# An adaptive-layernorm transformer layer on eight cores: the first norm by single tiles, two more buffers for mod weights, two loads moved

**Trace summary.** The page is one execution under the profiler, slowest core; times in us unless marked ns, Lnnn a source line. Parts: engine busy times, 40 slices in busy tenths (PEclk is TensorE's granted clock), DMA queues, the critical chain, the costliest instruction groups (busy, mean ns, idle before and its releaser), DMA issues.

```text
span 2601.2 us, 43050 instructions; the slowest of 8 cores (2591.7 to 2601.2 us)
## 1 busy us (share of the span) xinstructions
PE 2376.1 (91%) x17336; PEld 1326.0 (51%) x17616; DVE 605.5 (23%) x1344; ACT 515.1 (20%) x864; POOL 138.8 (5%) x261
## 2 busy tenths in 40 slices
PE   0256999999999999879899999999999999999999
PEld 0234667776667766624344444444444444444444
DVE  3433343333333333313600101001010100000000
ACT  1421333333333333413400000000000000000000
POOL 0011000000000000100000000000000000000000
PEclk8567999999999999989899999999999999999999
DMA  9767434355333453694154344344434438554520
GB/s 235 180 113 144 74 74 74 73 98 97 77 74 72 85 99 64 102 203 138 53 97 81 68 78 81 73 90 81 80 68 80 81 72 155 122 118 103 119 73 33
DMA packets 62447, 252.57 MB, mean 97 GB/s; under 512 B 7984, under 2 KB 8496, under 8 KB 47920
## 3 DMA queue, kind: packets, MB, share of 16 engines
q0 software_dynamic: 37008, 184.76, 40.0%
q1 hardware_dynamic: 25248, 65.03, 8.3%
HBM read 405.15 MB, written 16.78 MB: 162 GB/s over the span
## 4 chain that ended last, share of the span: by engine, by line
PE 87%; DMA 7%; DVE 3%; issue 2%; ACT 1%; SPq 0%; DVEq 0%; POOL 0%; ACTq 0%; POOLq 0%
PE PS L843 33%; PE PS L859 17%; PE PS L560 12%; PE PS L574 9%; PE PS L821 3%; DMA ARENA<-xtok 3%; PE PS L741 3%; PE PS L770 2%; PE PS L733 2%; DMA ARENA<-wmod 2%; DMA ARENA<-xoT 2%; ACT ARENA L887 1%; PE PS L633 1%; PE PS L654 1%; PE PS L587 1%
## 5 line engine op out<-in xcount | busy, mean ns | idle before, releaser
L843 PE MATMUL PS<-ARENA 128*128 128x512 bf16 x4014 | 885.2, 381 | 13.1 <-ACT ARENA L953 8.8
L843 PEld LDWEIGHTS PS<-ARENA 128*128 128x128 bf16 x4096 | 401.8, 98 | 496.3 <-issue 16.4
L859 PE MATMUL PS<-ARENA 128*128 128x512 bf16 x2007 | 440.0, 379 | 2.2
L560 PE MATMUL PS<-ARENA 128*128 128x512 bf16 x1380 | 329.5, 379 | 6.6
L859 PEld LDWEIGHTS PS<-ARENA 128*128 128x128 bf16 x2048 | 200.4, 98 | 241.6
L937 ACT ACTIVATE ARENA<-PS 128x512 bf16<-128x512 f32 x352 | 209.8, 596 | 459.6 <-PE PS L741 258.5
L1248 DVE TENSOR_TENSOR ARENA<-ARENA,PS 128x512 bf16<-128x512 bf16 x128 | 88.0, 688 | 780.6 <-ACT ARENA L987 780.6
L574 PE MATMUL PS<-ARENA 128*128 128x128 bf16 x4096 | 256.5, 219 | 4.9 <-issue 4.6
L574 PEld LDWEIGHTS PS<-ARENA 128*128 128x128 bf16 x4096 | 235.6, 98 | 11.7 <-issue 7.9
L987 ACT ACTIVATE ARENA<-PS 128x512 bf16<-128x512 f32 x128 | 76.3, 597 | 789.3 <-PE PS L843 757.3
L560 PEld LDWEIGHTS PS<-ARENA 128*128 128x128 bf16 x1440 | 133.1, 98 | 140.4 <-issue 7.7
(11 more groups left out here) (106 smaller groups left out, 1280.5 us busy)
## 6 DMA issues: line engine op xcount, KB each, us to landing
ARENA<-wu POOLq DMA_DIRECT2D x64, 1024.0 KB, 7.8
ARENA<-wmod POOLq DMA_DIRECT2D x96, 512.0 KB, 11.6
ARENA<-wl POOLq DMA_DIRECT2D x32, 1024.0 KB, 9.0
ARENA<-wqkv POOLq DMA_DIRECT2D x48, 512.0 KB, 10.5
ARENA<-xtok SPq DMA_DIRECT2D x16, 1024.0 KB, 14.5
ARENA<-ARENA SPq DMA_DIRECT2D x96, 128.0 KB, 2.3
ARENA<-wo POOLq DMA_DIRECT2D x16, 512.0 KB, 27.4
ARENA<-xoT SPq DMA_DIRECT2D x32, 256.0 KB, 3.5
```

What stands on the lines that cost most here:

```text
L560: mm = e.matmul(bank(F_BANK[t]), wqkv_sb[:, n % 2, part, dc, :], hT[:, dc, i * 512:(i + 1) * 512], start=(dc == 0), stop=(dc == NDC - 1))
L843: mm = e.matmul(bank(2 * (k % 4) + proj), wu_sb[:, hc % 3, proj, dc, :], h2[:, hf, dc, :], start=(dc == 0), stop=(dc == NDC - 1))
L859: mm = e.matmul(bank((2 * dc + hf) % 8), wl_sb[u % 8][:, hl, :], act_at(part * 32 + hl)[:, hf * 512:(hf + 1) * 512], start=(part == 0 and ...
```

**Starting point.**

| | before |
|---|---|
| time, median of 3 (lowest to highest) | 2601.92 us (2601.32 to 2602.91) |
| profiled execution: its own time | 2602.71 us |
| its span on the slowest core (core 6) | 2601.2 us |
| spans of the 8 cores | 2591.7 to 2601.2 us |
| busy share of the span: PE, DVE, ACT, POOL | 91%, 23%, 20%, 5% |

**Reference program.**

```python
mod = (_silu(c) @ wmod).reshape(4, 6, 1, -1)       # six vectors of 2048 per batch element
sa, ca, ga, sb, cb, gb = (mod[:, i] for i in range(6))
ga = (2 * (ga >= 0) - 1) * jnp.maximum(jnp.abs(ga), 0.25)
gb = (2 * (gb >= 0) - 1) * jnp.maximum(jnp.abs(gb), 0.25)
h = _layernorm(x, axis=-1) * (1 + ca) + sa         # x: (4, 2048, 2048) float32; the "first norm"
x = x + ga * attention(h, Wq, Wk, Wv, Wg, Wo)      # 16 heads of 128, rope, three gated branches
h = _layernorm(x, axis=-1) * (1 + cb) + sb
x = x + gb * ffn(h, w_gating, w_linear)            # hidden size 8192, gelu gate
```

**Patch.**

1. Statistics, rstd, normalisation, transposes and copies go tile by tile. Four chunks of one tile share a PSUM bank, and a copy writes four chunks of hT, 128 tokens each. ACT copies out a tile after it has normalised the next one; DVE copies it out after the statistics of the next one.
2. Mod weights have eight buffers (the two new ones lie where rope's halves come later), and a gemv stands after tiles 3, 6, 9, 12 and 15; the sixth gemv and those after it stand between the chunks of Q and K (before: from the seventh on).
3. All x loads stand ahead of the loads of the constant tables in the queue of SyncE (before: the tables stood after eight x tiles).
4. The loads of the second head's weights wait for two rope results of the first head (before: only for the end of the transposes).
5. DVE drains the first two V tiles before the first rope, and the others between the ropes and right after them.

```diff
@@ -247,7 +247,9 @@
 UP_ORDER = [(hc, hf) for hf in range(2) for hc in range(3)] + \
            [(hc, hf) for hc in range(3, NHC) for hf in range(2)]
 UP_NO = {u: k for k, u in enumerate(UP_ORDER)}
-MOD_SLOT = [i % 6 for i in range(32)] + [i % 4 for i in range(64)]
+MOD_SLOT = [i % 8 for i in range(32)] + [i % 4 for i in range(64)]
+
+MOD_AFTER = {3: 0, 6: 1, 9: 2, 12: 3, 15: 4}
 MOD_VAL, MOD_PRIOR = [], []
 _cnt, _lastin = {}, {}
 for _i, _s in enumerate(MOD_SLOT):
@@ -288,7 +290,7 @@
 
     c0_ld, c1_ld, wg_ld = sem("c0_ld"), sem("c1_ld"), sem("wg_ld")
     x_ld = [sem(f"x_ld{i}") for i in range(4)]
-    wm_ld = [sem(f"wm_ld{i}") for i in range(6)]
+    wm_ld = [sem(f"wm_ld{i}") for i in range(8)]
     w_ld = [sem(f"w_ld{i}") for i in range(2)]
     sw_ld = [sem(f"sw_ld{i}") for i in range(2)]
     wo_ld = [sem(f"wo_ld{i}") for i in range(NDC)]
@@ -389,7 +391,7 @@
     bnst = V_(SC0 + 10496, [128, 4, 4, 6], F32)
     XN_OFF = [B + 12288, B + 16384, B + 20480, B + 57472]
     xn = [V_(o, [128, D], BF16) for o in XN_OFF]
-    WM_OFF = [DD + 16384 + 4096 * i for i in range(4)] + [B + 45184, B + 28672]
+    WM_OFF = [DD + 16384 + 4096 * i for i in range(4)] + [B + 45184, B + 28672, B + 49280, B + 53376]
     wm_sb = [V_(o, [128, NDC, 128], BF16) for o in WM_OFF]
 
     wo_sb = V_(A, [128, NDC, NDC, 128], BF16)
@@ -431,14 +433,12 @@
                 e.wait_ge(xn_rdy, t - 3)
             e.dma_start(out=x_sb[:, t % 4, :], in_=xtok[t * 128:(t + 1) * 128, :]
                         ).then_inc(x_ld[t % 4], 16)
-        for t in range(8):
+        for t in range(NDC):
             load_x(t)
         for dst, src in ((cos, cos_c), (sin, sin_c), (eexp, eexp_c), (tri, tri_c), (am, am_c),
                          (cmpadd, cmpadd_c), (curadd, curadd_c),
                          (swam.rearrange("p a n -> p (a n)"), swam_c)):
             e.dma_start(out=dst, in_=src).then_inc(c1_ld, 16)
-        for t in range(8, 16):
-            load_x(t)
 
         for h in range(H):
             for i in range(3):
@@ -496,13 +496,14 @@
             for part in range(3):
                 e.dma_start(out=wqkv_sb[:, h % 2, part], in_=wqkv[h, :, part]
                             ).then_inc(w_ld[h % 2], 16)
-        for c in range(6):
+        for c in range(8):
             load_mod(c)
         load_qkv(0)
         e.dma_start(out=wg_sb, in_=wg).then_inc(wg_ld, 16)
-        for c in range(6, 32):
+        for c in range(8, 32):
             load_mod(c)
         e.wait_ge(xt_full, 64)
+        e.wait_ge(rope_done, 2)
         load_qkv(1)
         for h in range(H):
             for k in range(4):
@@ -640,19 +641,18 @@
                 "SC": sc_tile, "T": t_tile, "MG": mg_tile}
 
 
-        def xt_window(w):
-            e.wait_ge(xn_rdy, 4 * w + 4)
-            for dc in range(NDC):
-                b = w * NDC + dc
-                if b >= 6:
-                    p = b - 6
-                    if p % 2 == 0:
-                        e.wait_ge(xt_evA, p // 2 + 1)
-                    else:
-                        e.wait_ge(xt_evV, p // 2 + 1)
+        def xt_tile(t):
+            e.wait_ge(xn_rdy, t + 1)
+            for i in range(4):
+                b = 4 * t + i
+                if b >= 6 and b % 2 == 0:
+                    e.wait_ge(xt_evA, (b - 6) // 2 + 1)
+                elif b >= 6:
+                    e.wait_ge(xt_evV, (b - 6) // 2 + 1)
                 for k in range(4):
+                    dc = 4 * i + k
                     mm = e.matmul(bank(b % 6)[:, k * 128:(k + 1) * 128],
-                                  xn[k][:, dc * 128:(dc + 1) * 128], ident,
+                                  xn[t % 4][:, dc * 128:(dc + 1) * 128], ident,
                                   start=True, stop=True)
                 mm.then_inc(xt_full, 1)
 
@@ -668,21 +668,16 @@
                 mm.then_inc(gm_done, 1)
 
         e.wait_ge(c0_ld, 32)
-        xt_window(0)
-        e.wait_ge(silu_rdy, 1)
-        gemv(0)
-        xt_window(1)
-        gemv(1)
-        gemv(2)
-        xt_window(2)
-        gemv(3)
-        gemv(4)
-        xt_window(3)
-        gemv(5)
+        for t in range(NDC):
+            xt_tile(t)
+            if t == 3:
+                e.wait_ge(silu_rdy, 1)
+            if t in MOD_AFTER:
+                gemv(MOD_AFTER[t])
         e.wait_ge(xt_evA, 32)
         e.wait_ge(xt_evV, 32)
         for dc in range(NDC):
-            if 6 <= dc + 1 < NDC:
+            if 5 <= dc + 1 < NDC:
                 gemv(dc + 1)
             if dc == 0:
                 e.wait_ge(w_ld[0], 48)
@@ -869,28 +864,28 @@
         e.wait_ge(c0_ld, 32)
         e.activation(silu1, csb, AF.Exp, scale=-1.0).then_inc(silu_e, 1)
 
-        def rstd_of(w):
-            e.wait_ge(st_rdy, w + 1)
-            e.activation(rstd1[:, 4 * w:4 * w + 4], mv[:, 4 * w:4 * w + 4, 1], AF.Ln, bias=epsv
-                         ).then_inc(act_ln, 1)
-            e.wait_ge(act_ln, w + 1)
-            e.activation(rstd1[:, 4 * w:4 * w + 4], rstd1[:, 4 * w:4 * w + 4], AF.Exp,
-                         scale=-0.5).then_inc(rs_rdy, 1)
+        def xt_out(t):
+            for i in (0, 2):
+                b = 4 * t + i
+                e.wait_ge(xt_full, b + 1)
+                e.activation(hT[:, 4 * i:4 * i + 4, t * 128:(t + 1) * 128],
+                             bank(b % 6).rearrange("p (c n) -> p c n", c=4), AF.Copy
+                             ).then_inc(xt_evA, 1)
         e.wait_ge(init_rdy, 4)
-        for w in range(4):
-            rstd_of(w)
-            e.wait_ge(nm_rdy, w + 1)
-            if w >= 1:
-                e.wait_ge(xt_full, 16 * w)
-            for k in range(4):
-                t = 4 * w + k
-                e.activation(xn[k], x_sb[:, k, :], AF.Identity, bias=nmr[:, t:t + 1],
-                             scale=rstd1[:, t:t + 1]).then_inc(xn_rdy, 1)
-            for dc in range(0, NDC, 2):
-                b = w * NDC + dc
-                e.wait_ge(xt_full, b + 1)
-                e.activation(hT[:, dc, w * 512:(w + 1) * 512], bank(b % 6), AF.Copy
-                             ).then_inc(xt_evA, 1)
+        for t in range(NDC):
+            e.wait_ge(st_rdy, t + 1)
+            e.activation(rstd1[:, t:t + 1], mv[:, t, 1:2], AF.Ln, bias=epsv).then_inc(act_ln, 1)
+            e.wait_ge(act_ln, t + 1)
+            e.activation(rstd1[:, t:t + 1], rstd1[:, t:t + 1], AF.Exp, scale=-0.5
+                         ).then_inc(rs_rdy, 1)
+            e.wait_ge(nm_rdy, t + 1)
+            if t >= 4:
+                e.wait_ge(xt_full, 4 * (t - 3))
+            e.activation(xn[t % 4], x_sb[:, t % 4, :], AF.Identity, bias=nmr[:, t:t + 1],
+                         scale=rstd1[:, t:t + 1]).then_inc(xn_rdy, 1)
+            if t >= 1:
+                xt_out(t - 1)
+        xt_out(15)
 
         def drain(t):
             kind, n, i = t
@@ -1004,19 +999,23 @@
         e.tensor_tensor(silu, silu1, csb, ALU.mult).then_inc(silu_rdy, 1)
         lnk = 2
 
-        def stats1(w):
+        def stats1(t):
             nonlocal lnk
-            for k in range(4):
-                t = 4 * w + k
-                e.wait_ge(x_ld[k], 16 * (w + 1))
-                for q in range(4):
-                    e.bn_stats(out=bnst[:, k, q, :], in_=x_sb[:, k, q * 512:(q + 1) * 512]
-                               ).then_inc(dve_ln, 1)
-                    lnk += 1
-                e.wait_ge(dve_ln, lnk)
-                mm = e.bn_aggr(out=mv[:, t, :], in_=bnst[:, k])
-                mm.then_inc(dve_ln if k < 3 else st_rdy, 1)
-                lnk += k < 3
+            e.wait_ge(x_ld[t % 4], 16 * (t // 4 + 1))
+            for q in range(4):
+                e.bn_stats(out=bnst[:, t % 4, q, :], in_=x_sb[:, t % 4, q * 512:(q + 1) * 512]
+                           ).then_inc(dve_ln, 1)
+                lnk += 1
+            e.wait_ge(dve_ln, lnk)
+            e.bn_aggr(out=mv[:, t, :], in_=bnst[:, t % 4]).then_inc(st_rdy, 1)
+
+        def xt_out(t):
+            for i in (1, 3):
+                b = 4 * t + i
+                e.wait_ge(xt_full, b + 1)
+                e.tensor_copy(hT[:, 4 * i:4 * i + 4, t * 128:(t + 1) * 128],
+                              bank(b % 6).rearrange("p (c n) -> p c n", c=4)
+                              ).then_inc(xt_evV, 1)
 
         def mod_evac(dc):
             e.wait_ge(gm_done, 2 * dc + 2)
@@ -1025,24 +1024,22 @@
             e.tensor_copy(modv[:, dc:dc + 1], bank(6 + dc % 2)[:, 1:2]).then_inc(mod_ev, 1)
 
         stats1(0)
-        for w in range(4):
-            e.wait_ge(rs_rdy, w + 1)
-            e.scalar_tensor_tensor(nmr[:, 4 * w:4 * w + 4], mv[:, 4 * w:4 * w + 4, 0], -1.0,
-                                   rstd1[:, 4 * w:4 * w + 4], ALU.mult, ALU.mult
-                                   ).then_inc(nm_rdy, 1)
-            if w < 3:
-                stats1(w + 1)
-            for dc in range(1, NDC, 2):
-                b = w * NDC + dc
-                e.wait_ge(xt_full, b + 1)
```

(26 more changed lines are left out.)

**Forecast.** The prediction took the kernel to be bound by loads up to the end of the first head's Q and K matmuls (219.8 us). Gains of 34 us and 5 us summed to 39 us, giving 2563 us, range 2551 to 2580.

**Effect.** The edit saved 0.7% of the run time.

The changed kernel took 2585.01 us (median of four executions: 2583.84, 2584.06, 2585.97 and 2649.68 us) against 2602.41 us. The ratio is 0.993 with a 95% interval of 0.9911 to 0.995: faster by 0.7%, where 1.5% was forecast. The profiled execution took 2583.84 us. (In ratios, and in lists of times from here on, executions in which a whole die was more than 1% behind the other at a lower clock are left out; they took 2591 to 3036 us for whatever kernel, and in the longest the four cores of such a die had a mean granted clock of 0.80 to 0.81.)

A forecast was written before the change was run, and what follows sets the result against it.

The forecast's parts named there:

- The DMA engines idle for 42 us of the start, and tiles let x stream: Load-bound start, up to the first head's Q and K: four-tile windows leave about 42 us DMA idle; x can stream by tile.
- 7.3 us a tile, the last tile done near 129 us, then 57 us to the end of Q and K at 186 us: Start: sixteen x tiles loaded near 121 us, then 61 us less some 4 for mod blocks and matmuls; gain 34 us.
- 178 us without any idle: End of the first head's Q and K matmuls if the DMA engines never idled, instead of 219.8 us.
- The swap falls to about 3 us, PE isn't held by V drains; 5 us: After Q and K: swap of halves falls from 11.09 us, V drains behind rope stop holding PE; 5 us more gain.
- The terms for the start: Gains up to the head stages: 34 us from Q and K ending earlier, 5 us from swap and V drains; sum 39.

**Why the prediction was wrong in the time and right in the start.**

**Main cause of the measured outcome.** Two effects. The start is 43.3 us shorter on the slowest core, because the DMA engines no longer stand idle between windows of x tiles: the head stages begin at 208.3 us instead of 251.5 us. And in the first measurement cores 4 and 5 were granted a TensorE clock of 0.81, between its two usual levels (0.50 and 1.00 of 2.4 GHz), from 215 to 376 us, after an idle gap at 0.50 and 5 us of dense matmuls at 1.00; that cost them 22.6 us, and the slowest core is the metric. With the other cores at 2552 to 2560 us the kernel came out at 2585 us. Where no core fell behind like that, in seven executions on two further occasions, the same kernel took 2560.5 to 2564.9 us, ratios 0.983 and 0.9845.

**"The DMA engines idle for 42 us of the start, and tiles let x stream": right.** The engines are full from 6.5 to 169 us after the change. (One of the slices that the prediction calls near-empty, 156 to 162.5 us, was 0.7 busy; the total holds.) With the norm by tiles, the eight mod buffers and the x loads first, but without the later loads and the new order of V drains, the kernel took 2564.6 and 2565.8 us against some 2602 us: these three make nine tenths of the gain. They weren't tried one by one.

**"7.3 us a tile, the last tile done near 129 us, then 57 us to the end of Q and K at 186 us": both terms off, the sum too late by 6 us.** The last tile was done at 116 us: after the first four (29.0 us) a tile took 6.1 us (the other twelve landed from 32.4 to 106.2 us). But the way from there to the end of Q and K took 64 us and not 57, because the same loads were merely waiting longer behind: the sum of the loads decides, and the bound given for that, 178 us without any idle, is what came (177.96 to 179.91 us on the eight cores). The mistake was to add two stretches that share one resource; the idle that a row shows gave the better number. Q and K ended 40.6 us sooner, where 34 us were forecast.

**"The swap falls to about 3 us, PE isn't held by V drains; 5 us": the swap right, the gain half.** Rope needs the halves of Q and K swapped by DMA, and the swap had run beside weight loads that now come later. The half of a swap that took 11.09 us takes 3.98 us. But the way from the end of Q and K to the head stages falls only from 31.1 to 28.4 us (medians of the eight cores): 2.7 us. Late loads alone, put into the kernel before, brought that way to 23.8 us. So the new order of V drains seems to give back 4 to 5 us. In the changed kernel the swap of Q landed at 182.7 us on core 5, but DVE began the first rope at 187.8 us, behind its copies of the first two V tiles:

```profile
183.59 0.69 DVE L1102 CAST ARENA<-PS 128x512 bf16<-128x512 f32 x1 [6.76 <-PE PS L575]
...
187.16 0.69 DVE L1102 CAST ARENA<-PS 128x512 bf16<-128x512 f32 x1 [2.88 <-PE PS L575]
187.77 0.68 DVE L1054 TENSOR_TENSOR ARENA<-ARENA 128x1024 bf16<-128x1024 bf16 x1
```

The copy of the last K block at 190.4 us, and with it the last swap, stand behind that rope. With late loads and the old order the first rope began 0.1 us after its swap had landed. The new norm with the late loads and the old order of drains wasn't tried.

**Luck in the sum.** The terms for the start missed on opposite sides (34 us against 40.6, 5 against 2.7), and so their sum, 39 us, came near the measured 43.3. That the kernel takes near 2563 us where no core falls behind is owed in part to that.

**The step that failed: the rest of the kernel was taken to run as before.** The sum had terms for the start alone and put everything behind it at no change, without a reason. From the head stages on the slowest core had needed 2349.7 us (2601.2 - 251.5); core 5 now needed 2374.0 us. The forecast of 2563 us had no term for a clock below 1.00 in the dense part, and its range, 2551 to 2580 us, ended 5 us below the measured median.

**What brings the stretch at 0.81 on stays open.** Two reasons were tried. That dense matmuls meet full DMA engines (195 to 227 us): the same overlap was there on the later occasions, with all cores at 1.00, and in the kernel before with only the second head's loads late, core 2 came to 0.81 while its own DMA engines were idle. That all cores start their dense part together, within 2.4 us: that same kernel had a pair of cores at 0.81, though its cores entered the head stages up to 12.9 us apart, and on the later occasions the cores started together as well (within 2.6 us in the traced executions) and none fell. So neither is enough by itself, and neither is needed (the loads, as far as the core itself goes). All four executions of the changed kernel on the first occasion had cores 4 and 5 at 2578 to 2584 us, and none of the seven later ones above had such a pair; whether that was the chip, or a chance that the change raises, the runs can't tell.

The Trainium skill, "TensorE: Matmul & The Clock Gate", Part 1, describes a limiter of peak current that takes a whole die to 13/16 of the full clock once three of its cores run dense matmuls, for as long as the load lasts. The 0.81 of these traces is that ratio; but it took two cores of a die while the other two stayed at 1.00, and ended at 376 us (in the other traced case at 319 us) with TensorE as busy as before. The executions without a trace come nearer to the page: in one of the changed kernel (2585.97 us) all four cores of a die came to 2581 to 2584 us, and in one of the kernel before with the second head's loads late (3036 us) a whole die had a mean of 0.80 to 0.81. But on the later occasions all eight cores ran the same dense matmuls at 1.00 in the traced executions. The measurement decides: in this case all-core dense matmuls didn't bring 0.81 each time, and how many cores it took, and for how long, differed.

**What to carry to other kernels.**

When a stage is bound by loads, read the DMA row in fine slices and count its idle: that bound (178 us) was better than a sum of paces by stage, since here a tile that came sooner only let the other queue's bytes come later. The norm that loads, normalises and transposes one tile at a time kept the queues full here, where windows of four tiles had emptied them. And with eight cores the slowest one is the metric: look at the span and clock of each core before explaining a gain that is too small, and time the kernel on another occasion before blaming the change.

**What the runs showed of the hardware that was not expected.**

- A pair of cores of one die was granted 0.81 of the clock for 161 us while the other pair had 1.00 (128x512 matmuls 436 against 379 ns on average), at a cost of 22.6 us. In the kernel before with the second head's loads late, cores 2 and 3 had it from 217 to 319 us, straight from 0.50, and core 2's DMA engines were idle when it came to 0.81.
- A small transfer pays for the queue beside it: half of a swap (128 KB) landed in 2.2 to 2.4 us on quiet DMA engines (the swap of Q in the changed kernel, on all cores) and in 6.6 to 9.3 us beside weight loads of another queue (the same swap in the kernel before). By the Trainium skill, "DMA: Bandwidth & Descriptors", section "Queues, rings and completion order", each DMA engine goes round its queues packet by packet, so such transfers share the engines. The traces show that they share, by a factor of 3 to 4 in the time, and not how.
